# New instruction orders on all engines of an eight-core transformer kernel, bias rows loaded later, and wq centred earlier

### What is the reference?

```python
# layer 0, attention: 8 heads of 32, relu(q), relu(k), linear attention
qkv = LN(x) @ w_qkv.T;  q, k = relu(q), relu(k);  v_pad = pad(v, ones row)
vk = einsum('bhen,bhdn->bhed', v_pad, k)
out = einsum('bhed,bhdn->bhen', vk, q)
out = out[:, :, :-1] / (out[:, :, -1:] + EPS)
x = x + out @ w_proj.T + b_proj
# layer 0, MoE: top-1 of two experts, gate Wg
h0 = gelu(LN(x) @ W0a.T + b0a);  out0 = h0 @ W0b.T + b0b
h1 = relu(LN(x) @ W1a.T + b1a);  out1 = h1 @ W1b.T + b1b
x = x + out0 * mask0 + out1 * (1 - mask0)
# layer 1, attention: 16 heads of 128 attend over the heads' feature axis
att = softmax(q @ k / sqrt(128));  x = x + (att @ v) @ Wo + bo
# layer 1, FFN: w1, w2 ternary by mean absolute value
x = x + gelu(LN(x) @ w1q.T + b1) @ w2q.T + b2
```

### What was edited?

The four lists get new orders. On PE, `heat.4` moves ahead of `T.0.0`, and `wc.wq` takes its place behind `T.0.1`; `vk` comes before `q.3`, `pr.3` before `T.1.0`. `heat.0` has 7 matmuls in place of 14, `heat.2` 4 in place of 2. The Gelu table is asked for behind `M`, no longer at the start, and each such call writes a column of its own. The projection's bias row is loaded by itself, the other rows behind the weights. On POOL `bdiff` and the rounding of weights stand at other places, and the `B` stages wait for the load that they use.

```diff
@@ -52,7 +37,7 @@
 UNITS = 2 * NG
 F1T = F1 // P
 HB = 4
-HEAT = (14, 4, 2, 4, 6, 4, 6, 4, 4, 4, 4, 4)
+HEAT = (7, 4, 4, 4, 6, 4, 6, 4, 4, 4, 4, 4)
 XSLOTS = 3
 
 
@@ -63,31 +48,31 @@
 
 
 PE_ORDER = """
-heat.0 wc.wk T.0.0 T.0.1 heat.4 K.0 wc.wq T.0.2 T.0.3 K.1 q.0 ks.0 K.2 q.1 ks.1 K.3 q.2 ks.2 X.0 ks.3 X.1 X.2 X.3 q.3
-vk OT.0 OT.1 M OT.2 pr.0 pr.1 pr.2 OT.3 T.1.0 T.1.1 pr.3 H.0.0 H.0.1 H.0.2 T.1.2 H.0.3 H.1.0 H.1.1 H.1.2 T.1.3 H.1.3
-Y.0.0 Y.0.1 H.2.0 H.2.1 H.2.2 Y.1.0 fs ws H.2.3 Y.1.1 vt.0 H.3.0 vt.1 H.3.1 H.3.2 H.3.3 Y.2.0 Y.2.1 Y.3.0 Y.3.1 RW.0
-G.0 G.1 G.2 G.3 RW.1 kb.0 kb.1 kb.2 s.0 s.1 RW.2 t.0 RW.3 t.1 U.0 U.1 o.0 o.1 heat.1 heat.5 T.3.0 T.3.1 heat.2 h3.0
+heat.0 wc.wk heat.4 T.0.0 T.0.1 wc.wq T.0.2 T.0.3 K.0 K.1 q.0 ks.0 X.0 K.2 K.3 q.1 ks.1 ks.2 ks.3 X.1 X.2 X.3 q.2 OT.0
+vk q.3 M OT.1 pr.0 OT.2 pr.1 OT.3 pr.2 pr.3 T.1.0 T.1.1 H.0.0 H.0.1 H.0.2 H.0.3 H.1.0 T.1.2 H.1.1 H.1.2 Y.0.0 Y.0.1
+T.1.3 H.1.3 H.2.0 Y.1.0 H.2.1 H.2.2 H.2.3 fs ws Y.1.1 vt.0 H.3.0 H.3.1 Y.2.0 vt.1 H.3.2 H.3.3 Y.2.1 Y.3.0 Y.3.1 G.0
+RW.0 G.1 G.2 G.3 RW.1 kb.0 kb.1 kb.2 s.0 s.1 RW.2 t.0 RW.3 t.1 U.0 U.1 o.0 o.1 heat.1 heat.5 T.3.0 T.3.1 heat.2 h3.0
 h3.1 h3.2 h3.3 y3.0 y3.1 y3.2 y3.3
 """
 ACT_ORDER = """
-pre.gelu T.0.0 W.wk T.0.1 K.0 W.wq R.0.0 T.0.2 T.0.3 K.1 q.0 K.2 R.0.1 q.1 K.3 R.0.2 q.2 R.0.3 W.w0a xk q.3 OT.0 OT.1
-M W.w1a W.w1b OT.2 W.w0b fa.0 N.1.0 OT.3 N.1.1 T.1.0 T.1.1 H.0.0 N.1.2 H.0.1 T.1.2 H.0.2 fa.1 H.0.3 N.1.3 H.1.0 H.1.1
-fa.2 fa.3 T.1.3 W.wo3 H.1.2 H.1.3 W.wo0 W.k W.wo1 H.2.0 H.2.1 ws W.wo2 H.2.2 vt.0 H.2.3 H.3.0 H.3.1 vt.1 H.3.2 H.3.3
-pre.exp R.2.0 N.2.1 R.2.1 N.2.2 R.2.2 N.2.3 R.2.3 evG sx s.0 s.1 t.0 pre.gelu t.1 evR U.0 U.1 T.3.0 T.3.1 h3.0 h3.1
-h3.2 h3.3
+W.wk T.0.0 T.0.1 T.0.2 W.wq R.0.0 K.0 R.0.1 T.0.3 K.1 q.0 W.w0a K.2 K.3 R.0.2 R.0.3 W.w0b q.1 W.w1a W.w1b xk q.2 OT.0
+q.3 M pre.gelu.0 OT.1 OT.2 OT.3 fa.0 N.1.0 N.1.1 T.1.0 T.1.1 H.0.0 H.0.1 H.0.2 N.1.2 H.0.3 H.1.0 fa.1 T.1.2 N.1.3
+W.wo3 fa.2 fa.3 H.1.1 T.1.3 H.1.2 H.1.3 H.2.0 H.2.1 H.2.2 W.wo0 W.k ws H.2.3 W.wo1 H.3.0 H.3.1 vt.0 R.2.0 H.3.2 H.3.3
+vt.1 N.2.1 R.2.1 N.2.2 R.2.2 N.2.3 R.2.3 evG sx W.wo2 pre.exp.1 s.0 s.1 pre.gelu.2 t.0 evR t.1 U.0 U.1 T.3.0 T.3.1
+h3.0 h3.1 h3.2 h3.3
 """
 DVE_ORDER = """
-S.0.0 T.0.0 lW.wk S.0.1 N.0.0 S.0.2 T.0.1 lW.wq K.0 T.0.2 S.0.3 N.0.1 N.0.2 T.0.3 K.1 K.2 lR.0.0 N.0.3 K.3 lD.0 nd.0
-lD.1 lN.0 nd.1 xk lD.2 nd.2 vk lD.3 M nd.3 pr.0 S.1.0 pr.1 S.1.1 pr.2 T.1.0 T.1.1 S.1.2 pr.3 lW.w0b.0 S.1.3 lW.w1a.1
-lH.0.0 lH.0.1 mk.0 lH.0.2 mk.1 lH.0.3 lH.1.0 mk.2 T.1.2 mb.0 Y.0.0 lH.1.1 T.1.3 mb.1 lH.1.2 lH.1.3 mb.2 lH.2.0 lH.2.1
-Y.0.1 Y.1.0 S.2.0 fs Y.1.1 lH.2.2 ft.0 lH.2.3 S.2.1 N.2.0 mk.3 lH.3.0 lH.3.1 lH.3.2 lH.3.3 Y.2.0 mb.3 Y.2.1 Y.3.0 ft.1
-S.2.2 Y.3.1 S.2.3 ft.2 lR.2.2 lR.2.3 evG lW.wo3 ft.3 lsx kb.0 kb.1 kb.2 s.0 s.1 p.0 pb.0 p.1 pb.1 ft.4 ft.5 evR wb.0
-wb.1 o.0 S.3.0 o.1 S.3.1 N.3.0 N.3.1 T.3.0 T.3.1 ft.6 ft.7 h3.0 h3.1 lg.0 h3.2 lg.1 lg.2 h3.3 lg.3 y3.3
+S.0.0 lW.wk T.0.0 T.0.1 N.0.0 S.0.1 S.0.2 lW.wq N.0.1 lR.0.0 K.0 S.0.3 T.0.2 T.0.3 K.1 N.0.2 N.0.3 K.2 K.3 lD.0 nd.0
+lD.1 lN.0 nd.1 xk lD.2 vk nd.2 M lD.3 nd.3 pr.0 S.1.0 pr.1 S.1.1 pr.2 pr.3 T.1.0 T.1.1 S.1.2 S.1.3 lW.w0b.0 lW.w1a.1
+lH.0.0 lH.0.1 mk.0 lH.0.2 lH.0.3 mb.0 mk.1 Y.0.0 mb.1 lH.1.0 T.1.2 T.1.3 lH.1.1 lH.1.2 lH.1.3 mk.2 mb.2 Y.0.1 lH.2.0
+lH.2.1 Y.1.0 lH.2.2 S.2.0 fs ft.0 Y.1.1 lH.2.3 S.2.1 mk.3 N.2.0 lH.3.0 lH.3.1 Y.2.0 lW.wo3 lH.3.2 lH.3.3 mb.3 Y.2.1
+ft.1 Y.3.0 S.2.2 Y.3.1 S.2.3 ft.2 lR.2.2 lR.2.3 ft.3 ft.4 evG ft.5 lsx kb.0 kb.1 kb.2 s.0 s.1 p.0 p.1 pb.0 pb.1 ft.6
+evR wb.0 wb.1 o.0 S.3.0 o.1 S.3.1 N.3.0 N.3.1 T.3.0 T.3.1 ft.7 h3.0 lg.0 h3.1 lg.1 h3.2 h3.3 lg.2 lg.3 y3.3
 """
 POOL_ORDER = """
-S.0.0 S.0.1 S.0.2 B.0.1 B.0.2 bdiff S.0.3 lR.0.1 lR.0.2 lR.0.3 lN.1 B.0.0 lN.2 lW.w0a.1 B.0.3 lN.3 lW.w1b.0 S.1.0
-S.1.1 lW.w0a.0 lW.w1b.1 lW.w0b.1 S.1.2 B.1.0 lW.w1a.0 B.1.1 S.1.3 B.1.3 B.1.2 wf lW.wo0 lW.k.1 S.2.0 S.2.1 lR.2.1
-lR.2.0 lW.k.0 S.2.2 S.2.3 lW.wo1 B.2.0 lW.wo2 S.3.0 S.3.1 B.3.0
+S.0.0 S.0.1 B.0.1 S.0.2 S.0.3 B.0.2 B.0.0 lR.0.1 lR.0.2 lR.0.3 B.0.3 lW.w0a.1 lW.w1b.0 lW.w0a.0 lN.1 lN.2 lN.3 S.1.0
+S.1.1 lW.w1b.1 lW.w0b.1 lW.w1a.0 S.1.2 bdiff B.1.0 B.1.1 S.1.3 B.1.3 B.1.2 wf lW.wo0 S.2.0 S.2.1 lW.k.1 lW.k.0 lR.2.1
+lR.2.0 B.2.0 S.2.2 S.2.3 lW.wo1 lW.wo2 S.3.0 S.3.1 B.3.0
 """
 
 
@@ -235,7 +220,7 @@
 
 
         x_in_s, ident_set = sem("x_loaded"), sem("identity_set")
-        cols_in, rows_in = sem("columns_loaded"), sem("rows_loaded")
+        cols_in, bproj_in, rows_in = sem("columns_loaded"), sem("bproj_loaded"), sem("rows_loaded")
         WEIGHTS = ("wk", "wq", "wv", "proj", "w0a", "w0b", "w1a", "w1b", "k", "q", "v", "bv")
         w_in = {k: sem(f"weight_{k}_loaded") for k in WEIGHTS}
         SPLIT = ("wk", "wq", "w0a", "w0b", "w1a", "w1b", "k")
@@ -449,9 +434,11 @@
             sp.dma_start(cols[:], columns[:, P:]).then_inc(cols_in, 16)
             load("wv", wv)
             load("proj", wproj)
-            sp.dma_start(rowc[:], rows.partition_broadcast(P)).then_inc(rows_in, 16)
-            for k, src in (("w0a", w0a), ("w0b", w0b), ("w1a", w1a), ("w1b", w1b)):
+            load("w0a", w0a)
+            sp.dma_start(rowc[:, 0:C], rows[0:C].partition_broadcast(P)).then_inc(bproj_in, 16)
+            for k, src in (("w0b", w0b), ("w1a", w1a), ("w1b", w1b)):
                 load(k, src)
+            sp.dma_start(rowc[:, C:], rows[C:].partition_broadcast(P)).then_inc(rows_in, 16)
             sp.dma_start(f1raw[:], f1).then_inc(f_in, 16)
             sp.dma_start(f2raw[:], f2).then_inc(f_in, 16)
 
@@ -521,9 +508,11 @@
                 elif kind == "B":
 
                     k, p = at
-                    pool.wait_ge(rows_in, 16)
                     if k == 0:
+                        pool.wait_ge(bproj_in, 16)
                         pool.wait_ge(xT_filled, turn(("T", 0, p)) + 1)
+                    else:
+                        pool.wait_ge(rows_in, 16)
                     pool.wait_ge(xn_ready, norm(k, OWN - 1 if k == 3 else p) + 1)
                     xs = x[:, 2 * p:2 * p + 2, :]
                     bias = row[{0: "bproj", 1: "b1b", 2: "bo", 3: "fb2"}[k]].rearrange("p (a c) -> p a c", a=1)
@@ -612,7 +601,9 @@
                     act.wait_ge(ws_filled, 1)
                     nc.scalar.activation(wos[:], ps[:, 6, :], ACT.Copy).then_inc(ws_ready, 1)
                 elif kind == "pre":
-                    nc.scalar.activation(smax[:, 4, 0:1], onesf[:, 0:1], {"exp": ACT.Exp, "gelu": ACT.Gelu}[at[0]])
+                    name, spare = at
+                    nc.scalar.activation(smax[:, 4, spare:spare + 1], onesf[:, 0:1],
+                                         {"exp": ACT.Exp, "gelu": ACT.Gelu}[name])
                 elif kind == "evG":
                     for c in range(CH):
                         act.wait_ge(g_filled, c + 1)
```

### What did one profiled run look like?

How to read it: one execution, slowest core, us unless ns; L and a number is a source line. 1 busy time by engine, 2 the same in 40 slices (tenths; PEclk the granted TensorE clock), 3 DMA queues, 4 the chain that set the end, 5 groups by cost and what they waited for, 6 DMA issues and landing times.

```text
span 141.9 us, 2467 instructions; the slowest of 8 cores (139.9 to 141.9 us)
## 1 busy us (share of the span) xinstructions
PE 133.2 (94%) x832; PEld 118.6 (84%) x832; DVE 102.5 (72%) x245; ACT 76.1 (54%) x146; POOL 69.2 (49%) x86
## 2 busy tenths in 40 slices
PE   6979999999994999999999999999999999997991
PEld 5858999999783888899697989999998898984990
DVE  2039796699792697589999389639728889955982
ACT  4024876834878159999955499800543027502620
POOL 4004239746999699258998103191897000026000
PEclk9999999999999599999999999999999999999999
DMA  4999999600000049992000000000000000000002
GB/s 92 240 270 302 285 375 319 249 5 2 0 0 2 0 139 335 229 344 69 0 0 5 0 0 2 0 5 0 0 0 0 0 5 0 0 0 2 2 0 74
DMA packets 2892, 11.89 MB, mean 84 GB/s; under 512 B 320, under 2 KB 704, under 8 KB 2240
## 3 DMA queue, kind: packets, MB, share of 16 engines
q1 hardware_dynamic: 2880, 11.74, 26.9%
HBM read 11.48 MB, written 0.26 MB: 83 GB/s over the span
## 4 chain that ended last, share of the span: by engine, by line
PE 82%; DMA 6%; POOL 3%; DVE 3%; issue 2%; ACT 1%; SPq 0%; DVEq 0%; ACTq 0%
PE ps L927 64%; PE ps L918 11%; DMA x<-in_x 6%; PE ps L963 4%; PE ps L1005 2%; PE ps L942 1%; ACT xn L396 1%; POOL rstd L508 1%; POOL w1b_l L357 1%; POOL Q L430 1%; DVE den L754 1%; PE ps L1095 1%; PE ps L1176 1%; DVE den L751 0%; POOL vare L502 0%
## 5 line engine op out<-in xcount | busy, mean ns | idle before, releaser
L502 POOL TENSOR_SCALAR vare<-mv 128x2 f32<-128x2 f32 (+1 forms) x14 | 3.5, 252 | 39.4 <-DVE mv L706 39.3
L530 POOL TENSOR_TENSOR x<-x,rowc 128x512 f32<-128x512 f32 x10 | 13.3, 1331 | 7.6 <-DVE xn L399 5.2
L701 DVE BATCH_NORM_STATS2 stats<-x 128x6 f32<-128x256 f32 x26 | 9.8, 416 | 7.3 <-DMA x<-in_x 7.1
L606 ACT ACTIVATE hh<-ps,cols 128x512 fp32r<-128x512 f32 x16 | 11.2, 702 | 4.0 <-PE ps L927 4.0
L396 ACT ACTIVATE xn<-x,shift,rstd 128x256 f32<-128x256 f32 x14 | 7.7, 600 | 10.4 <-POOL shift L514 10.4
L566 ACT ACTIVATE xTh<-ps 128x512 fp32r<-128x512 f32 (+1 forms) x10 | 5.4, 552 | 14.3 <-PE ps L963 14.3
L373 DVE TENSOR_TENSOR hl<-ps,hh 128x512 fp32r<-128x512 f32 x16 | 10.5, 685 | 2.7 <-ACT ps L607 2.7
L797 DVE SCALAR_TENSOR_TENSOR x<-ps,mask,x 128x256 f32<-128x256 f32 x16 | 6.9, 477 | 5.7 <-PE ps L927 5.7
L607 ACT ACTIVATE ps<-ps,cols 128x512 f32<-128x512 f32 x16 | 10.9, 680 | 0.0
L942 PE MATMUL ps<-ones 128*128 128x512 f32 x30 | 9.6, 470 | 1.3 <-DVE ones L679 1.3
L508 POOL TENSOR_TENSOR rstd<-vare,mhalf 128x2 f32<-128x2 f32 (+1 forms) x14 | 9.7, 695 | 0.6
(11 more groups left out here) (207 smaller groups left out, 426.3 us busy)
## 6 DMA issues: line engine op xcount, KB each, us to landing
wo_raw<-in_wo SPq DMA_DIRECT2D x1, 2048.0 KB, 10.9
rowc<-in_rows SPq DMA_DIRECT2D x1, 1152.0 KB, 12.1
x<-in_x SPq DMA_DIRECT2D x1, 1024.0 KB, 7.8
f1raw<-in_f SPq DMA_DIRECT2D x1, 1024.0 KB, 18.5
f2raw<-in_f SPq DMA_DIRECT2D x1, 1024.0 KB, 20.2
w0a_raw<-in_w0a SPq DMA_DIRECT2D x1, 512.0 KB, 12.8
w0b_raw<-in_w0b SPq DMA_DIRECT2D x1, 512.0 KB, 13.7
w1a_raw<-in_w1a SPq DMA_DIRECT2D x1, 512.0 KB, 14.6
```

Source lines behind the costliest of these rows:

```text
L530: nc.gpsimd.tensor_tensor(xs, xs, bias.to_broadcast([P, 2, C]), ALU.add).then_inc(biased, 1)
L606: nc.scalar.activation(hh[e][:, f, :], bank, func, bias=bias)
L701: last = nc.vector.bn_stats(stats[:, n % 8, i, :], x[:, t, :])
```

### What were the times without the change?

| | |
|---|---|
| time before, median of 3 runs | 143.75 us (142.14 to 154.24) |
| profiled execution, time | 144.09 us |
| its span, slowest core (core 2) | 141.9 us |
| its cores | 139.9 to 141.9 us |
| PE busy | 133.2 us (94%) |
| PE weight load busy | 118.6 us (84%) |
| DVE busy | 102.5 us (72%) |
| ACT busy | 76.1 us (54%) |
| POOL busy | 69.2 us (49%) |
| share of the chain that ended last | PE 82%, DMA 6%, POOL 3%, DVE 3%, issue 2%, ACT 1% |

### Faster or slower?

Run time went down by 2.4%.

| | before | after |
|---|---|---|
| time, median | 143.75 us (142.14 to 154.24) | 139.53 us (139.47 to 139.72, 4 runs) |
| ratio | | 0.9756 (95% interval 0.9716 to 0.9797) |
| profiled execution, time | 144.09 us | 139.47 us |
| span of the slowest core | 141.9 us (core 2) | 137.7 us (core 7) |
| its cores | 139.9 to 141.9 us | 136.7 to 137.7 us |

Beside the first four experiments the kernel before was executed twenty more times, with a median of 143.42 us; where too few of its executions stood beside an experiment to form a ratio, times and the spans of cores at full clock are compared.

The account below looks back on a forecast made before the run. PE, busy 133.2 of 141.9 us, was taken to set the end through its chain of waits. 1.4 + 1.9 + 1.2 - 0.4 - 0.3 = 3.8 us off 143.75 gave 139.9 us, range 137.4 to 143.0.

Parts of the forecast that it names:

- three terms: Savings counted: 1.4 us at the start, 1.9 us in the middle, 1.2 us from the half clock.
- the start: First transposes on PE: six fillers moved ahead, wq's centring in their place, take 1.38 us off the chain; counted 1.4 us.
- The middle: Layer 1's first transposes: last projection pair ahead of them and earlier denominators save 1.9 of 2.06 us of waits.
- The half clock: Eight matmuls behind the middle gaps, 3.07 us on core 2: closing the gap gives the slowest core 1.2 of 2.0 us.
- two more fillers: Ahead of the last layer: cost at most 0.47 us; counted with the table load as 0.4 us.
- table load: Gelu load in the middle of ScalarE's work, 1.28 us at the start before, about covered by projection work beside it.
- new small waits: Waits newly arising from the change, no place given; counted as a cost of 0.3 us.
- The strongest way to the other side: ScalarE and VectorE fall behind PE, gap stays or moves, clock dips longer: about 145 us; slower given 0.06.

Follow-up runs that it names:

- the first four experiments: Kernel before: middle waits filled, 142.04 us; only PE's start changed, 143.64 us. Kernel after: fillers back behind T.0.1, 141.66 us; last projection pair back behind transposes, 144.09 us.

### Why was the prediction right in its sum and wrong in its terms?

- The prediction summed 3.8 us off 143.75 us and gave 139.9 us; the kernel took 139.53 us, ratio 0.9756. That the sum came out near is luck: its three terms were all mis-sized, one too large and two too small, and two of its costs did not come.

- The main cause of the outcome is the start. From the first transpose to the copy of M the kernel takes 25.14 us in place of 27.63, of which 0.44 us is a transpose moved out, so 2.05 us are gained, and the same on every core. The prediction put 1.4 us there, and for a wrong reason: it took the six fillers (1.38 us) to stand on the chain by themselves. The step that failed is that taking them off PE's chain would by itself shorten it. With only PE's start changed (fewer and earlier fillers, wq's centring earlier) the kernel kept its time (ratio 1.0006), since PE then waited 1.06 us for VectorE's low part of a transposed tile and 0.22 us for that of K. PE was busy without a gap from 10 to 30 us before, and so looked like the only limit; VectorE was right behind it. With ScalarE's beginning (weights rounded and the next tile evacuated ahead of K) and VectorE's (both transposed tiles first) changed as well (and fillers put ahead of layer 1's first transposes), the old kernel gained 1.1 to 1.4 us in this stretch, and 1.6 us with one power moved forward on GpSimd. In the new kernel the same fillers put back cost 1.31 us of it.

- GpSimd's list was not in the sum at all, and in the new kernel more hangs on it than on any term of the sum. Before, the power that gives the last pair's reciprocal deviation stood behind two bias additions and the two differences of rows. In the new kernel with that old list (and the rows early) PE waits 2.2 us for the third pair's low part of K, the stretch takes 27.55 us again, and the time is 143.75 us. In the old kernel the same order cost little, and PE's waits did not show it: PE wanted that low part 16.6 us behind the first transpose and wants it 14.8 us behind it now, and VectorE's old list makes it before the rows that need the power, the new one behind them. Moving that one power forward in that rebuilt old kernel gave 0.24 and 0.49 us on two cores. The bias rows' place in the queue changed alone left cores at full clock at 136.8 to 137.8 us; it matters because it lets the differences stand later.

- The middle. The prediction took 1.9 of the 2.06 us of waits for normalised rows as saved, by the last projection pair moving ahead of the transposes and by earlier denominators; at full clock 0.67 us were. The rows come no more than 0.1 us sooner, so the waits are filled and not removed. It missed that the last projection pair was doing work where it stood: it covered the evacuation of the last transposes. With it in front, PE waits 0.78 us before the experts' first matmul, and 0.46 us for the last normalised rows remain.

- The half clock was rightly named and under-sized: 1.2 us in the sum, 12.65 - 11.07 = 1.58 us between two cores of the same execution in the stretch from M's copy to the experts. (The prediction set 3.07 us for eight matmuls on the slow core beside 1.73 us from another view; in one view they took 3.07 and 1.89 us.) That idle waits cause it is shown both ways. With eight fillers in the waits of the old kernel, which move nothing earlier, all cores ran at full clock and the time fell to 142.04 us (ratio 0.9907, 0.9878 to 0.9935). With the last projection pair put back behind the transposes in the new kernel, on PE and on VectorE, PE idled 1.06 and 0.93 us on core 0 and 0.6 us was lost on a core at full clock (span 138.2 us), but other cores fell to 0.50 of the clock, two of them with a further gap of 2.4 us among the experts, and the kernel took 144.09 us (ratio to before 1.004). So this one placement decides over the whole gain, and more through the clock and what follows than by its own 0.6 us. The Trainium skill, TensorE: Matmul & The Clock Gate, section "What's actually happening", says of it that "the default state is throttled, and activity releases the throttle"; the runs agree, with 0.50 behind idle waits and 1.00 behind the same waits filled. Which cores fall differs from run to run, three of eight in the profiled execution before, none in two of twenty others; the slowest sets the time.

- The costs. The prediction counted 0.4 us for two more fillers and a table load, and 0.3 us for new small waits. The new wait was the 0.78 us told above, already within the 0.67 us of the middle; the other two did not come. Two more fillers ahead of the last layer's first matmuls were put at up to 0.47 us: from the second of the last transposes to the last matmul took 8.81 us before (127.94 to 136.75 on core 0) and 8.82 us after (125.68 to 134.50 on core 7). The first of those matmuls came 0.20 us later behind the transpose, 1.18 in place of 0.98 us, and the last did not. The Gelu table load in the middle (1.28 us) ran beside the projection and PE showed no wait for it.

- The strongest way to the other side, about 145 us by ScalarE and VectorE falling behind PE so that the gap stays and the clock dips, did not happen with the change as a whole. The change comes near it when one of its parts is missing: 144.09 us without the new place of the last projection pair, 143.75 us with GpSimd's old order.

- GpSimd beside VectorE. An operation of VectorE on 128 x 16 elements in SBUF took 0.17 us alone and 1.00 us while GpSimd worked; it began in the middle of GpSimd's addition and ended with it. VectorE alone and beside GpSimd, then GpSimd, kernel before, core 2:

```profile
32.09 0.17 DVE L754 TENSOR_SCALAR den<-den 128x16 f32<-128x16 f32 x1
...
37.85 1.00 DVE L754 TENSOR_SCALAR den<-den 128x16 f32<-128x16 f32 x1
```

```profile
37.55 1.27 POOL L530 TENSOR_TENSOR x<-x,rowc 128x512 f32<-128x512 f32 x1
```

  The long one ended at 38.85 us, GpSimd's at 38.82. The subtractions that read PSUM took 0.68 us each on average in both kernels. The Trainium skill, SBUF — State Buffer, section "SBUF: two separate sides", tells of a shared pair of ports that GpSimd's instructions and certain ones of VectorE take for a whole instruction each, the other waiting; the trace agrees by that 1.00 us. The new placement freed this operation on the middle's path (0.17 us at 33.38 and 35.94 us), but VectorE's busy time did not fall in sum, 102.5 to 104.7 us: the gate's products went from 0.53 to 0.95 us each. Its share of the gain was not measured apart.

### What carries over to other kernels?

An engine that is busy without a gap hides how close the others are: before counting a filler or a moved block as saved, follow the other engines' lists through the same stretch and ask what the first engine would wait for if it came there earlier by that much (here 1.38 us, of which 1.28 came back as waits). Where cores run the same list and the slowest counts, an idle wait can cost again through the clock: here two waits of 2.06 us in sum cost a core 1.58 us more, and filling them with matmuls on ones recovered 1.3 us. A tiny operation that others wait for (here a power of 0.7 us; with GpSimd's old order around it the start of the new kernel took 2.4 us more) should stand ahead of long ones on the same engine, however idle that engine looks. A block moved into a wait gains only what it did not cover where it stood: here 0.6 of 1.73 us.

### What did the runs show that was not expected?

- Two idle waits of 1.14 and 0.92 us put three of eight cores to half clock in the profiled execution before, and none with the waits filled; with waits of 1.06 and 0.93 us in the new kernel six of eight cores showed mean clocks of 0.974 to 0.988, two of them behind a second gap as well. The eight matmuls behind took 3.30 us, and 1.89 us at full clock.
- wq's centring now stands where a late load can hold PE: in one execution with the rows early PE of one core waited 1.3 us for x and 1.0 us for wq, ran the centring in 3.62 us in place of 1.73 and ended at 140.5 us, against 136.8 to 137.8 us for the others.
- Whether a pair of VectorE's additions lasts through one or two of GpSimd's 2.4 us operations hung on tenths of a microsecond: with the last projection pair put back it took 3.02 us on a core where it started 0.32 us ahead of the first of them, and 5.21 us on one with a lead of 0.04 us, where PE then had a gap of 2.44 us. In the kernel after the lead is 0.18 to 0.39 us on the eight cores and the pair takes 3.02 to 3.07 us; the margin was not tested further.
- The switch of ScalarE's table in the middle took 1.28 us, and the next operation followed at once.
